# FFN passages with odd products in other waits, y0's squares on VectorE, x2's inverse root by a reciprocal

**Profiler page.** How to read it: one execution, slowest core, us unless ns; L and a number is a source line. 1 busy time by engine, 2 the same in 40 slices (tenths; PEclk the granted TensorE clock), 3 DMA queues, 4 the chain that set the end, 5 groups by cost and what they waited for, 6 DMA issues and landing times.

```text
span 53.9 us, 1235 instructions; the slowest of 8 cores (53.2 to 53.9 us)
## 1 busy us (share of the span) xinstructions
PE 47.5 (88%) x432; PEld 38.3 (71%) x432; DVE 26.7 (49%) x95; ACT 20.4 (38%) x58; POOL 19.7 (37%) x71
## 2 busy tenths in 40 slices
PE   2996499998999989999989899789999999999920
PEld 0354358787897968979365755189999999999910
DVE  2032537378837359710244391625836648437720
ACT  4511300179571453285230993016521430431300
POOL 4795703999100965486104001240594000000000
PEclk9999999999999999999999999999999999999999
DMA  0394998999989999999400000000000000000001
GB/s 0 81 138 142 248 301 285 295 288 303 331 273 329 305 313 309 232 280 271 135 5 0 0 0 0 0 0 0 0 0 0 0 18 0 0 0 0 0 0 49
DMA packets 5638, 6.65 MB, mean 123 GB/s; under 512 B 672, under 2 KB 3872, under 8 KB 5632
## 3 DMA queue, kind: packets, MB, share of 16 engines
q1 hardware_dynamic: 5632, 6.57, 43.6%
HBM read 6.50 MB, written 0.07 MB: 122 GB/s over the span
## 4 chain that ended last, share of the span: by engine, by line
PE 65%; DMA 9%; DVE 7%; ACT 5%; POOL 3%; issue 3%; SPq 1%; DVEq 0%; ACTq 0%
PE ps L704 16%; PE ps L719 10%; DMA ctxp<-in_ctx 9%; PE ps L400 4%; POOL rstd L285 3%; PE ps L630 3%; PE ps L678 3%; PE ps L606 2%; PE ps L499 2%; DVE mx L890 2%; PE ps L528 2%; PE ps L665 2%; PE ps L532 2%; PE ps L557 2%; PE ps L414 2%
## 5 line engine op out<-in xcount | busy, mean ns | idle before, releaser
L704 PE MATMUL ps<-XT,ew 128*128 128x128 f32 x76 | 9.7, 276 | 0.0
L704 PEld LDWEIGHTS ps<-XT,ew 128*128 128x128 f32 x76 | 9.0, 192 | 0.0
L719 PE MATMUL ps<-ew,am 128*128 128x128 f32 (+1 forms) x48 | 6.7, 278 | 0.0
L285 POOL TENSOR_TENSOR rstd<-sumsq,neghalf 128x1 f32<-128x1 f32 x5 | 2.8, 552 | 9.1 <-ACT square L755 8.7
L719 PEld LDWEIGHTS ps<-ew,am 128*128 128x128 f32 (+1 forms) x48 | 6.0, 191 | 0.1
L410 PE MATMUL ps<-zeros 128*128 128x512 bf16 x12 | 4.4, 506 | 1.0 <-DVE zeros L865 1.0
L1013 DVE TENSOR_TENSOR am<-ps,sg 128x384 f32<-128x384 f32 x4 | 2.2, 557 | 3.1 <-PE ps L704 2.9
L285 POOL TENSOR_TENSOR rstd<-mv,neghalf 128x1 f32<-128x1 f32 x5 | 2.7, 555 | 1.3 <-DVE mv L847 1.1
L410 PEld LDWEIGHTS ps<-zeros 128*128 128x128 bf16 x12 | 1.3, 123 | 2.6 <-issue 1.3
L863 DVE TENSOR_TENSOR YN<-ps,rstd 128x128 f32<-128x128 f32 x3 | 0.9, 291 | 4.5 <-POOL rstd L285 4.5
L1004 DVE SCALAR_TENSOR_TENSOR X<-ps,wexp,X 128x128 f32<-128x128 f32 x8 | 2.8, 345 | 0.7 <-PE ps L719 0.3
(11 more groups left out here) (222 smaller groups left out, 107.1 us busy)
## 6 DMA issues: line engine op xcount, KB each, us to landing
ew<-in_w SPq DMA_DIRECT2D x4, 384.0 KB, 7.6
ew<-in_w SPq DMA_DIRECT2D x4, 320.0 KB, 7.1
ew<-in_w SPq DMA_DIRECT2D x8, 128.0 KB, 5.6
mlp<-in_mlp SPq DMA_DIRECT2D x1, 521.0 KB, 7.2
qw<-in_qw SPq DMA_DIRECT2D x1, 384.0 KB, 5.5
ew<-in_w SPq DMA_DIRECT2D x8, 48.0 KB, 6.7
late<-in_late SPq DMA_DIRECT2D x1, 271.0 KB, 7.5
ctxp<-in_ctx SPq DMA_DIRECT2D x1, 256.0 KB, 5.1
```

The lines of the kernel that those rows point to most:

```text
L285: return g.tensor_tensor(power(name)[0], src, exponent[:], ALU.pow)
L704: last = pe.matmul(dst, ew1[:, e // 2, at:at + 128], XT[:], start=True, stop=True)
L719: last = pe.matmul(ps[:, B_OE + e % 2, 0:D], am[0:kn_, e % 2, j, :], ew2[0:kn_, e, j, :], start=(i == 0), stop=(i == NCHUNK - 1))
```

**Old kernel.**

- time, median of 3 runs: 55.78 us (55.71 to 55.83)
- the profiled execution's own time: 55.63 us
- its span on the slowest core (core 3): 53.9 us
- spans of the eight cores: 53.2 to 53.9 us
- granted TensorE clock, by core: 0.994 to 1.000
- PE, DVE, ACT, POOL busy: 88%, 49%, 38%, 37% of the span
- stretch 16.91 to 20.27 us (x2 transposed, first passage up to YN): PE busy 3.08 of 3.36 us
- stretch 20.27 to 24.81 us (second passage): PE busy 4.54 of 4.54 us
- stretch 24.81 to 29.71 us (third passage, queries): PE busy 4.56 of 4.90 us
- stretch 34.55 to 53.9 us (experts): PE busy 16.77 of 19.35 us

**Reference program.**

```python
x = x + tanh(g_xattn[0]) * cross_attention_with_mlp(layernorm(x), ctx)      # ends in h @ W2 + b2
x = x + tanh(g_ffn[0])   * ffn(layernorm(x))                                # below
x = x + tanh(g_xattn[1]) * linear_attention(layernorm(x), ctx)
x = x + tanh(g_ffn[1])   * mixture_of_experts(layernorm(x))

def ffn(x):                      # w[i] is dequantised from int32 and has a low-rank part added
    h = x
    for blk in range(3):
        y = h @ w[2*blk].T + bias[2*blk] + lora(2*blk)
        y = gelu(layernorm(y, eps=1e-5) * gamma[blk] + beta[blk])
        h = h + y @ w[2*blk+1].T + bias[2*blk+1] + lora(2*blk+1)
    return h
```

**Patch.** Ahead of the second block, TensorE folds the second and third even weight around the transpose of the heads, and forms `w0cc` and `late2` between the MLP's last product and x2's transpose; VectorE and ScalarE copy them in the new places. `AT` is a sum of two tensors where it was a tensor and a scalar per partition. In the first passage ScalarE's square with its sum becomes VectorE's `tensor_tensor_reduce`, the scaled epsilon is the variance times FFN_EPS, and x2's power -1/2 on GpSimd is a reciprocal of `x2_std` on VectorE. `rxg` is formed ahead of `Y0`; the odd products 0 and 1 are in the first passage, odd product 2 and three of the four dense-weight products in the wait of the second; VectorE scales y1 ahead of the copy of `dense_w`. The banks move to suit.

```diff
-B_X2NT = 5
-B_Y = (3, 5, 4)
-B_ODD = (0, 1, 0)
+B_X2NT = 1
+B_Y = (4, 5, 4)
+B_ODD = (0, 3, 0)
...
 GpSimd
-            v2 = variance("x2")
-            root("x2_std", v2, half).then_inc(M["ln_power"], 1)
-            pool.wait_ge(M["ln_power"], power("x2_std")[1])
-            g.tensor_tensor(scaled_eps[:], power("x2_std")[0], eps_y[:], ALU.mult).then_inc(M["scaled_eps"], 1)
-            root("x2", v2, neghalf).then_inc(M["ln_power"], 1)
+            root("x2_std", variance("x2"), half).then_inc(M["ln_power"], 1)
             rstd_of("y0")
...
 TensorE
-            folded(0, 0).then_inc(F["fold"], 1)
+            folded(0, 0)
+            folded(1, 2)
             pe.wait_ge(M["heads_sb"], 1)
             transpose(bank(B_T), AO[:]).then_inc(F["headsT"], 1)
             pe.wait_ge(ld["mlp"], 16)
             spread_column(bank(B_DOWN), m("b2"))
-            pe.wait_ge(M["fold_sb"], 1)
-            pe.matmul(ps[:, B_W0CC, D:2 * D], center[:], fold[:, 0, :], start=True, stop=True).then_inc(F["w0cc"], 1)
+            folded(2, 3).then_inc(F["fold"], 1)
...
-            pe.wait_ge(M["w0cc_sb"], 1)
-            folded(1, 2)
-            folded(2, 3).then_inc(F["fold"], 1)
+            pe.wait_ge(M["fold_sb"], 2)
+            pe.matmul(ps[:, B_W0CC, D:2 * D], center[:], fold[:, 0, :], start=True, stop=True).then_inc(F["w0cc"], 1)
             pe.wait_ge(M["knvn"], 1)
             centered_row(ps[:, B_LATE, 0:D], m("fb")[:, 0:1], stop=True)
             pe.wait_ge(ld["late"], 16)
             pe.matmul(ps[:, B_LATE, D:2 * D], l("wq1_t"), center[:], start=True, stop=True).then_inc(F["late2"], 1)
+            pe.wait_ge(M["x2"], 1)
+            transpose(bank(B_T), X[:]).then_inc(F["x2T"], 1)
...
+            pe.wait_ge(M["late2_sb"], 1)
+            pe.matmul(bank(B_RX), center[:], late2[:, D:2 * D], start=True, stop=True).then_inc(F["rx"], 1)
             pe.wait_ge(M["x2T_sb"], 1)
+            pe.wait_ge(M["w0cc_sb"], 1)
             pe.matmul(bank(B_Y[0]), XT[:], w0cc[:], start=True, stop=True).then_inc(F["y"], 1)
             product(0, 1, 2)
             product(1, 1, 4)
             product(2, 3, 4).then_inc(F["prod"], 1)
-            pe.wait_ge(M["late2_sb"], 1)
-            pe.matmul(bank(B_RX), center[:], late2[:, D:2 * D], start=True, stop=True).then_inc(F["rx"], 1)
-            pe.wait_ge(ld["dense"], 16)
-            dense_weights()
+            centered_row(bank(B_Y[1]), m("fb")[:, 2:3])
+            eps_column(B_Y[1], D, "y1")
+            pe.wait_ge(M["rxg_sb"], 1)
+            odd_product(0)
             pe.wait_ge(M["x2n"], 1)
             transpose(bank(B_X2NT), XN[:]).then_inc(F["x2nT"], 1)
+            pe.wait_ge(M["y0s"], 1)
+            odd_product(1)
+            pe.wait_ge(ld["dense"], 16)
+            dense_weight(0)
             pe.wait_ge(M["yn"], 1)
             transpose(bank(B_T), YN[:]).then_inc(F["yT"], 1)
-
+            centered_row(bank(B_Y[2]), m("fb")[:, 4:5])
+            eps_column(B_Y[2], D, "y2")
             pe.wait_ge(M["h_sb"], 1)
-            centered_row(bank(B_Y[1]), m("fb")[:, 2:3])
-            eps_column(B_Y[1], D, "y1")
             pe.matmul(bank(B_Y[1]), hT[:, 0, :], fold[:, 1, :], start=False, stop=False)
             pe.wait_ge(M["prod_sb"], 1)
             pe.wait_ge(M["gT_sb"], 1)
             pe.matmul(bank(B_Y[1]), gT[:, 0, :], prod[:, 0, :], start=False, stop=True).then_inc(F["y"], 1)
             pe.wait_ge(M["h_sb"], 2)
-            centered_row(bank(B_Y[2]), m("fb")[:, 4:5])
-            eps_column(B_Y[2], D, "y2")
             pe.matmul(bank(B_Y[2]), hT[:, 1, :], fold[:, 2, :], start=False, stop=False)
             pe.matmul(bank(B_Y[2]), gT[:, 0, :], prod[:, 1, :], start=False, stop=False)
-            pe.wait_ge(M["rxg_sb"], 1)
-            odd_product(0)
-            odd_product(1)
+            pe.wait_ge(M["odd_sb"], 1)
+            odd_product(2)
+            for i in range(1, HALF):
+                last = dense_weight(i)
+            last.then_inc(F["dense_w"], 1)
             pe.wait_ge(M["yn"], 2)
             transpose(bank(B_T), YN[:]).then_inc(F["yT"], 1)
-            pe.wait_ge(M["odd_sb"], 1)
-            queries(gT[:, 0, :], odd[:, 0, :], start=True)
+            pe.wait_ge(M["odd_sb"], 2)
+            pe.wait_ge(M["resT_sb"], 1)
+            queries(resT[:], rx[:], start=True)
             eps_column(B_Q1, 2 * D, "q1")
             pe.wait_ge(M["gT_sb"], 2)
             pe.matmul(bank(B_Y[2]), gT[:, 1, :], prod[:, 2, :], start=False, stop=True).then_inc(F["y"], 1)
-            odd_product(2)
-            pe.wait_ge(M["resT_sb"], 1)
-            queries(resT[:], rx[:])
-            pe.wait_ge(M["odd_sb"], 2)
+            queries(gT[:, 0, :], odd[:, 0, :])
             queries(gT[:, 1, :], odd[:, 1, :])
-            pe.wait_ge(M["yn"], 3)
-            transpose(bank(B_T), YN[:]).then_inc(F["yT"], 1)
-
             pe.wait_ge(M["kp_sb"], 1)
             for b in range(NB):
                 last = pe.matmul(bank(B_KV[b], D + 2), kp[S * b:S * b + S, :], vx[S * b:S * b + S, :], start=True, stop=True)
             last.then_inc(F["kv"], 1)
+            pe.wait_ge(M["yn"], 3)
+            transpose(bank(B_T), YN[:]).then_inc(F["yT"], 1)
...
 ScalarE
-            act.wait_ge(F["w0cc"], 1)
-            a.copy(w0cc[:], ps[:, B_W0CC, D:2 * D]).then_inc(M["w0cc_sb"], 1)
             for j in range(4):
                 act.wait_ge(F["up"], j + 1)
                 a.activation(H1[:, j, :], bank(B_UP[j]), ACT.Gelu, bias=m("b1")[:, j:j + 1]).then_inc(M["up_sb"], 1)
+            act.wait_ge(F["w0cc"], 1)
+            a.copy(w0cc[:], ps[:, B_W0CC, D:2 * D]).then_inc(M["w0cc_sb"], 1)
+            act.wait_ge(F["late2"], 1)
+            a.copy(late2[:], bank(B_LATE, 2 * D)).then_inc(M["late2_sb"], 1)
...
             a.copy(XT[:], bank(B_T)).then_inc(M["x2T_sb"], 1)
-            act.wait_ge(F["late2"], 1)
-            a.copy(late2[:], bank(B_LATE, 2 * D)).then_inc(M["late2_sb"], 1)
-            act.wait_ge(M["scaled_eps"], 1)
-            act.wait_ge(M["y0s"], 1)
-            a.activation(square[:, 0:D], Y0[:], ACT.Square, scale=float(1 / np.sqrt(D)), bias=scaled_eps[:],
-                         accum_out=sumsq[:, 0:1]).then_inc(M["ln_sumsq"], 1)
             act.wait_ge(F["rx"], 1)
             a.copy(rx[:, 0:D], bank(B_RX)).then_inc(M["rx_sb"], 1)
             act.wait_ge(F["prod"], 1)
             a.copy(prod[:].rearrange("p n d -> p (n d)"), bank(B_PROD, 3 * D)).then_inc(M["prod_sb"], 1)
+            odd_copy(0)
             gelu(0)
             act.wait_ge(F["y"], 2)
             sum_squares("y1", bank(B_Y[1], D + 1))
-            odd_copy(0)
             odd_copy(1)
             gelu(1)
...
 VectorE
-            dve.wait_ge(F["fold"], 1)
-            v.tensor_copy(fold[:, 0, :], bank(B_FOLD)).then_inc(M["fold_sb"], 1)
             dve.wait_ge(F["headsT"], 1)
-            v.tensor_scalar(AT[:], bank(B_T), f("bv"), None, ALU.add).then_inc(M["AT_sb"], 1)
+            v.tensor_tensor(AT[:], bank(B_T), f("bv").to_broadcast([D, TOK]), ALU.add).then_inc(M["AT_sb"], 1)
             for gr in range(3):
                 weight_sum(1, gr)
+            dve.wait_ge(F["fold"], 1)
+            v.tensor_copy(fold[:, 0, :], bank(B_FOLD)).then_inc(M["fold_sb"], 1)
+            v.tensor_copy(fold[:, 1:3, :].rearrange("p n d -> p (n d)"), ps[:, B_FOLD, 2 * D:4 * D]).then_inc(M["fold_sb"], 1)
...
             stats("x2", X[:])
-            dve.wait_ge(F["fold"], 2)
-            v.tensor_copy(fold[:, 1:3, :].rearrange("p n d -> p (n d)"), ps[:, B_FOLD, 2 * D:4 * D]).then_inc(M["fold_sb"], 1)
+            dve.wait_ge(M["ln_var"], STATS.index("x2") + 1)
+            v.tensor_scalar(scaled_eps[:], mv[:, STATS.index("x2"), 1:2], FFN_EPS, None, ALU.mult).then_inc(M["scaled_eps"], 1)
+            dve.wait_ge(M["rx_sb"], 1)
+            dve.wait_ge(M["rx_fixed"], 1)
+            v.tensor_scalar(rxg[:], rx[:], tg[:, 2:3], None, ALU.mult).then_inc(M["rxg_sb"], 1)
             dve.wait_ge(F["y"], 1)
-            dve.wait_ge(M["late2_sb"], 1)
             std, n_std = power("x2_std")
             dve.wait_ge(M["ln_power"], n_std)
             v.scalar_tensor_tensor(Y0[:], late2[:, 0:D], std, bank(B_Y[0]), ALU.mult, ALU.add).then_inc(M["y0s"], 1)
-            normalize("x2", XN[:], X[:]).then_inc(M["x2n"], 1)
+            dve.wait_ge(M["scaled_eps"], 1)
+            dve.wait_ge(M["y0s"], 1)
+            v.tensor_tensor_reduce(out=y0_square[:], in0=Y0[:], in1=Y0[:], scale=1.0 / D, scalar=scaled_eps[:], op0=ALU.mult, op1=ALU.add,
+                                   accum_out=sumsq[:, SUMSQ.index("y0"):SUMSQ.index("y0") + 1]).then_inc(M["ln_sumsq"], 1)
+            link(v.reciprocal(r_x2[:], std))
+            v.tensor_scalar(XN[:], X[:], mv[:, STATS.index("x2"), 0:1], r_x2[:], ALU.subtract, ALU.mult).then_inc(M["x2n"], 1)
             scale("y0", YN[:], Y0[:]).then_inc(M["yn"], 1)
...
-            dve.wait_ge(M["rx_sb"], 1)
-            dve.wait_ge(M["rx_fixed"], 1)
```

(51 more changed lines are left out.)

**Effect.** The edit cost 0.52% of the run time.

The kernel became slower: 55.88 us median (55.59 to 56.29, 20 runs) against 55.63 us (20 runs of the kernel before beside them), a ratio of 1.0052 with a 95% interval of 1.003 to 1.0074, which is 0.29 us (0.17 to 0.41). Now and then an execution of either kernel is some per cent longer (up to 60.09 us before the change); the ratios in this document leave those out. The forecast was 55.56 us and faster.

The account below looks back on a forecast made before the run. The prediction took the three FFN passages as one serial chain, where TensorE's fill work costs time only ahead of the tokens' transposes or products. Its terms, -0.32 + 0.1 = -0.22 us at y2, gave 55.56 us, range 55.25 to 55.95.

Parts of the forecast that it names:

- The second passage gives 0.22 us: Second passage, YN to gelu: moving two odd products out cuts 0.94 us to the third passage's 0.72, a gain of 0.22.
- Another 0.1 us from an earlier query product: Second passage, between transpose and y2: the query product has company of the same length but starts earlier, gaining 0.1 us.
- Y0 comes 0.25 us later: First passage: VectorE scales rx before Y0, waiting for ScalarE's copies of w0cc, late2, XT and rx; Y0 0.25 us later.
- The squares on VectorE regain 0.2 us: First passage: squares on VectorE start without a hand-over and take no longer than on ScalarE, regaining about 0.2 us.
- TensorE's fill products in front of y0's transpose cost 0.15 us: First passage: odd product 1 and one dense product precede y0's transpose, costing some 0.15 us, part hidden under gelu.
- The later stages only shift: Third passage, queries and experts: they shift as they are, with no gain or loss of their own.
- a way to end slower, at about 56.0 us: First passage: normalised x2 so late that both products (0.43 + 0.22 us) stand fully before y0's transpose; about 56.0 us.

**Why the prediction was wrong.**

The main cause: rxg, which is rx (the centred query weight of the third block, 128x258) times the gate, was put into VectorE's queue ahead of the operation that makes Y0, and it waits for a long series of work on weights. Y0 starts 0.43 us later than before, 2.12 instead of 1.69 us after the residual add. With this scaling alone moved to idle GpSimd, Y0 starts at 1.77 us, all behind it comes 0.33 to 0.35 us earlier, and the kernel takes 0.997 of the kernel before (0.9945 to 0.9994) where the full change takes 1.0052. The Trainium skill, in Perfetto Trace Analysis, Tensor Engine Instruction, says that VectorE's execution queue is strictly first in, first out; the trace agrees, since y0's product is modelled to end at 18.52 us and Y0 starts at 18.90, behind rxg at 18.63.

Point by point:

- **The second passage gives 0.22 us, since two odd products hold its transpose.** Right in size: second YN to second gelu fell from 0.94 to 0.71 us. In the kernel before, with only these two products made two columns wide, the same 0.23 us came and the ratio was 0.994 (0.9913 to 0.9968). The path was seen in part only: the transpose ended just 0.07 us earlier without them, and 0.16 us came by ScalarE, whose copies of these products, late for the same reason, stood ahead of gelu.
- **Another 0.1 us from an earlier query product.** Wrong: from that gelu to the squares of y2 it takes 1.04 us before, after, and with the second passage's two odd products two columns wide. Gelu itself sets this stretch, and no product stood in it.
- **Y0 comes 0.25 us later.** This step failed most: it is 0.43 us. That rxg would delay Y0 was seen, but the wait was under-sized: the forecast counted ScalarE's four copies (w0cc, late2, XT, rx) and not the rx product of 0.50 us that stands on TensorE between the copies of late2 and rx. In the changed kernel late2's copy ends at 17.75 us, the rx product runs from 17.81 to 18.31, its copy starts at 18.33, rxg at 18.63 and Y0 at 18.90. With rxg on GpSimd, 0.35 of the 0.43 us came back. The 0.08 us left go by the trace with y0's product, which ends 0.16 us later than before (1.74 instead of 1.58 us after the residual add), past the copy of late2 that released Y0 before (1.59): XT's copy starts 0.10 us later (0.87 instead of 0.77) behind late2's on ScalarE, and the rx product stands ahead of y0's on TensorE. Neither was tried alone.
- **The squares on VectorE regain 0.2 us.** Too high: Y0 to YN fell from 1.60 to 1.51 us. The hand-over wasn't saved: Y0 ended at 19.24 and the squares started at 19.39, 0.15 us later, where ScalarE had started 0.09 us after Y0's end. What is saved is mainly the reading of the accumulator, 0.19 us on ScalarE and 0.08 on VectorE, and the operation itself, 0.40 and 0.35 us. With squares and inverse root put back, Y0 to YN took 1.59 us again.
- **TensorE's fill products in front of y0's transpose cost 0.15 us.** Right in size: YN to gelu grew from 0.85 to 0.99 us, and with the two products made two columns wide it was 0.84 to 0.85 again. The forecast hid part of this cost under gelu, and that failed: y1 is late by all of it, 0.48 us in sum (0.43 - 0.09 + 0.14), not by 0.1.
- **The later stages only shift.** Right: +0.25 us at the squares of y2 and +0.25 us at the last add.

The sum would have been -0.23 + 0.48 - 0.06 = +0.19 us for one core. The last term is the part up to the residual add, which the forecast left out: the sum of two tensors for AT took 0.29 us where the form with a scalar took 0.35. The times say +0.29 us with 0.17 to 0.41 as the interval. The forecast also named a way to end slower, at about 56.0 us: odd product 1 and the dense product fully in front of y0's transpose. These account for only 0.14 of the 0.48 us, so 55.88 us came close to that figure by another cause. The range of 55.25 to 55.95 us held the time with the direction wrong.

**What to carry to other kernels.**

Filling a wait with work that no token needs is free only if its inputs are ready before the wait begins. Follow the inputs of each filler back through all engines, and where they come by a copy and a product, put it behind the chain's next operation or on an engine that is idle (only the second was tried here). Look at the copies too: a late product also makes its copy late, and here that copy stood ahead of the chain's gelu and cost more than the product in front of the transpose. When an operation leaves one engine for another, look also at what now queues behind it there: here the normalised x2 came 0.64 us later, and TensorE's in-order queue passed this on to a transpose that doesn't depend on it. In short chains, count distances from one anchor inside a core; here they repeated within 0.02 us on eight cores in the first two passages, within 0.05 us at the last add, and told effects of 0.06 us apart, which the times could not.

**What the runs showed of the hardware that was not expected.**

Keeping two dependent operations on one engine did not bring the squares nearer to Y0: from the end of Y0 to the squares are 0.15 us on VectorE, where there were 0.09 us to ScalarE. It is no general price of a wait on VectorE. In the same kernel the statistics of X start 0.04 us after X's end, and XN 0.03 us after the end of the reciprocal that it reads. Whether the 0.15 us belong to the operation or to the two waits in front of it was not tried. Independent neighbours even overlap: Y0 started 0.27 us after rxg, an operation of 0.35 us.

GpSimd scaled the 128x258 tile in 0.49 us (with a second multiplication, by 1.0) where VectorE took 0.35. VectorE's Y0 ran beside it for 0.21 us and the squares for 0.13 us, and both kept their 0.35 us. Elsewhere the two engines did disturb each other. Timelines of VectorE and GpSimd, changed kernel, core 4:

```profile
21.30 0.53 DVE L946 TENSOR_SCALAR hT<-hT,mlp 128x128 f32<-128x128 f32 x1
21.75 0.27 DVE L947 TENSOR_SCALAR hT<-hT,fbsum 128x128 f32<-128x128 f32 x1
```

```profile
21.33 0.41 POOL L365 TENSOR_TENSOR kn<-kn,late 128x128 f32<-128x128 f32 x1
```

The two VectorE operations have the same shape, and the one beside GpSimd's sum takes 0.53 us instead of 0.27. In the kernel before, GpSimd's sum started at 20.70 us beside the second of the two, and now the second was the long one:

```profile
20.51 0.28 DVE L950 TENSOR_SCALAR hT<-hT,mlp 128x128 f32<-128x128 f32 x1
20.71 0.48 DVE L951 TENSOR_SCALAR hT<-hT,fbsum 128x128 f32<-128x128 f32 x1
```

The Trainium skill, in GPSIMD Engine Reference, Specifications, says that GpSimd shares its SBUF interfaces with VectorE, and that VectorE instructions contend with it in a 2-port perf mode or with two SBUF inputs. These pairs agree with a contention, with 0.20 to 0.26 us on one operation; their perf mode is not in the trace, so that the shared interface is the reason was not tested. The squares, whose two inputs are both Y0 in SBUF, showed none in their 0.13 us beside GpSimd. The two hT operations are off the path. The first YN is on it and runs beside another of GpSimd's sums in both kernels (0.43 us); no run moved that sum away.
